# A ring of twelve probability slots, and other moments for the steps of two attention stages

### What is the reference?

```python
# x, ctx: [8, 512, 256], 16 heads of 16 columns
x = layernorm(x + window_attn(x))        # each query sees itself and the 63 keys before it
x = layernorm(x + cross_attn(x, ctx))    # rotary q and k; all 512 keys, with a mask
x = layernorm(x + ffn(x))                # 8 experts, one a token (argmax of the router), 256-704-256, silu
# both attentions: softmax(q @ k.T / 4) @ v per head, then an output projection
```

### Which lines change?

The ring of probabilities gets 12 slots in place of 8, all moments in both tables are new, and S1 leads by 5 slots in the self stage (7 before) and by 9 in the cross stage (7 before). The steps and what each computes stay the same.

```diff
@@ -47,7 +47,7 @@
 EPS = 1e-5
 EXPERTS = 8
 MASKED = -1.0e30
-RING_W, RING_P = 3, 8
+RING_W, RING_P = 3, 12
 
 BIAS_HI, BIAS_LO = float(0xEE600000), float(0x000B2800)
 
@@ -75,54 +75,54 @@
 
 AT = (
     dict(
-        FK=(-8.54, -7.5, -5.82, -1.48, -0.22, 7.86, 9.38, 15.35,),
-        FQ=(-10.56, -10.18, -8.35, -5.4, 1.09, 4.75, 7.89, 19.89,),
-        SP=(-42.83, -32.6,),
-        PV=(17.15, 20.59, 23.22, 27.47, 31.96, 34.09, 37.24, 40.42,),
-        OE=(21.11, 27.78, 36.24, 40.07,),
-        MN=(2.18, 8.27, 17.98, 24.94,),
-        TO=(24.31, 31.59, 39.25, 43.6,),
-        MT=(5.95, 9.96, 20.85, 29.91,),
-        HQ=(-30.58, -23.91, -18.08, -14.51,),
-        PQ=(-27.66, -22.77, -18.05, -14.43,),
-        HK=(-24.91, -20.4, -16.51, -14.34,),
-        PK=(-24.5, -18.53, -16.08, -12.72,),
-        TP=(45.82, 47.71,),
-        HO=(49.24, 53.15,),
-        OU=(49.54, 53.29,),
-        LN=(51.19, 54.46, 59.73, 60.7, 66.03, 66.06, 66.62, 68.59, 68.64, 68.66, 68.96, 69.07, 69.6, 70.55, 71.34,
-            73.06,),
-        LD=(-57.89,),
-        LR=(44.43,),
+        FK=(-8.02, -7.94, -7.1, -3.32, -0.74, -0.17, 14.35, 18.98,),
+        FQ=(-9.05, -8.78, -3.43, -0.73, 1.35, 1.68, 11.98, 15.92,),
+        SP=(-41.58, -34.71,),
+        PV=(20.81, 20.99, 26.59, 29.94, 31.19, 36.82, 38.2, 41.85,),
+        OE=(22.42, 29.82, 36.91, 41.61,),
+        MN=(2.11, 10.76, 18.12, 27.02,),
+        TO=(24.53, 35.16, 39.85, 44.59,),
+        MT=(4.98, 12.91, 20.97, 29.28,),
+        HQ=(-28.59, -22.64, -20.55, -15.83,),
+        PQ=(-28.26, -20.83, -20.28, -15.54,),
+        HK=(-24.94, -20.63, -16.27, -15.12,),
+        PK=(-22.66, -20.62, -16.2, -13.78,),
+        TP=(46.54, 47.71,),
+        HO=(48.54, 50.42,),
+        OU=(48.62, 50.47,),
+        LN=(48.82, 51.17, 52.44, 61.2, 61.28, 61.54, 61.63, 62.04, 63.34, 63.66, 69.63, 70.48, 72.01, 72.73, 73.95,
+            74.66,),
+        LD=(-53.02,),
+        LR=(44.98,),
     ),
     dict(
-        FK=(-12.76, -10.84, -2.67, -0.28, 3.13, 18.07, 29.77, 47.87,),
-        FQ=(-15.45, -4.54, -0.67, 3.51, 4.36, 5.12, 38.66, 41.89,),
-        PV=(22.05, 26.83, 33.44, 33.82, 39.81, 43.37, 45.28, 50.88, 55.12, 57.15, 61.91, 65.66, 69.78, 75.2, 81.35,
-            81.6,),
-        OE=(35.84, 50.94, 65.61, 84.46,),
-        SP=(-68.3, -64.19,),
-        XT=(-66.82, -62.55,),
-        MN=(9.34, 24.8, 41.78, 57.6,),
-        TO=(48.29, 53.13, 71.27, 88.23,),
-        MT=(11.86, 26.85, 43.61, 59.08,),
-        HQ=(-56.45, -45.65, -39.68, -32.15,),
-        PQ=(-56.14, -45.04, -39.67, -32.14,),
-        HK=(-48.21, -43.68, -36.31, -27.52,),
-        PK=(-48.02, -43.13, -34.82, -25.95,),
-        TP=(95.19, 95.73,),
-        HO=(98.58, 105.67,),
-        OU=(100.84, 111.29,),
-        LN=(103.84, 113.85, 115.52, 119.55, 119.75, 120.45, 121.06, 121.61, 123.63, 124.3, 126.25, 127.66, 130.79,
-            131.44, 132.07, 133.35,),
-        RX=(137.09, 137.68,),
-        LG=(141.42,),
-        LD=(-76.17,),
-        LR=(100.36,),
+        FK=(-10.68, -9.74, -7.59, 0.48, 3.49, 25.52, 31.66, 36.94,),
+        FQ=(-17.04, -15.36, -13.02, -7.39, 5.93, 21.69, 23.24, 23.84,),
+        PV=(25.16, 27.96, 35.9, 35.91, 40.77, 42.75, 52.62, 54.43, 58.6, 60.1, 65.9, 67.72, 71.28, 74.32, 83.45,
+            83.98,),
+        OE=(38.01, 54.36, 69.66, 83.19,),
+        SP=(-73.23, -62.9,),
+        XT=(-60.87, -60.72,),
+        MN=(8.47, 23.47, 41.39, 57.01,),
+        TO=(50.1, 69.22, 72.52, 95.24,),
+        MT=(10.74, 27.97, 43.98, 58.91,),
+        HQ=(-55.34, -50.06, -46.9, -34.02,),
+        PQ=(-55.26, -48.55, -42.95, -34.01,),
+        HK=(-51.44, -48.39, -42.62, -25.93,),
+        PK=(-50.07, -46.93, -40.81, -25.9,),
+        TP=(97.4, 97.84,),
+        HO=(102.44, 110.35,),
+        OU=(109.2, 112.29,),
+        LN=(110.21, 117.02, 122.88, 123.01, 123.05, 124.59, 126.09, 128.65, 133.21, 135.01, 136.99, 137.77, 139.05,
+            140.97, 148, 153.79,),
+        RX=(157.98, 161.38,),
+        LG=(190.27,),
+        LD=(-75.83,),
+        LR=(99.2,),
     ),
 )
 
-LEAD = (7, 7)
+LEAD = (5, 9)
 
 
 BATCHES = 2 * BATCH
```

### What does the profiler show before the change?

How to read it: one execution, slowest core, us unless ns; L and a number is a source line. 1 busy time by engine, 2 the same in 40 slices (tenths; PEclk the granted TensorE clock), 3 DMA queues, 4 the chain that set the end, 5 groups by cost and what they waited for, 6 DMA issues and landing times. The chain is left out here.

```text
span 1389.9 us, 27845 instructions
## 1 busy us (share of the span) xinstructions
PE 1278.8 (92%) x8637; PEld 836.0 (60%) x8638; DVE 969.1 (70%) x3196; ACT 739.5 (53%) x1533; POOL 629.9 (45%) x1105
## 2 busy tenths in 40 slices
PE   6999999899878999999999999998639999999996
PEld 5777777677655545555555555543426666666664
DVE  5788888888647888787878787875244555555554
ACT  3667766577445777777777787866102111111110
POOL 4677776576976453545463636200011222222331
PEclk8899999899869999999999999998559999999997
DMA  1011011102201101010101111000194000000010
GB/s 61 18 59 49 18 33 49 49 4 63 71 2 32 32 17 47 17 48 18 46 32 32 33 33 32 2 33 17 50 366 148 29 28 30 26 28 28 27 33 6
DMA packets 42792, 60.72 MB, mean 44 GB/s; under 512 B 3917, under 2 KB 31183, under 8 KB 42672
## 3 DMA queue, kind: packets, MB, share of 16 engines
q1 hardware_dynamic: 38928, 49.89, 11.0%
q0 software_dynamic: 3744, 9.31, 2.2%
HBM read 45.56 MB, written 13.50 MB: 42 GB/s over the span
## 5 line engine op out<-in xcount | busy, mean ns | idle before, releaser
L684 ACT ACTIVATE probs<-att_s 128x512 f32<-128x512 f32 (+2 forms) x768 | 394.0, 554 | 150.4 <-PE att_s L593 66.8
L785 DVE TENSOR_REDUCE row_max<-att_s 128x1 f32<-128x512 f32 x512 | 334.0, 684 | 95.0 <-PE att_s L569 92.6
L569 PE MATMUL att_s<-kp,qp 64*128 64x512 f32 x512 | 210.6, 471 | 2.2 <-DVE row_max L785 2.1
L593 PE MATMUL att_s<-qp,kp 64*128 64x512 f32 x512 | 201.4, 466 | 11.4 <-DMA qp<-less_rows 9.1
L625 PE MATMUL att_po<-probs,vx 128*17 128x512 f32 (+2 forms) x2048 | 190.0, 473 | 10.8 <-POOL probs L887 10.7
L792 DVE CUSTOM_DVE_ANT_0 att_s<-att_s,band 128x192 f32<-128x192 f32 x512 | 169.2, 382 | 36.3 <-PE att_s L575 34.5
L593 PEld LDWEIGHTS att_s<-qp,kp 64*128 64x128 f32 x512 | 81.5, 187 | 122.8 <-ACT probs L684 81.9
L883 POOL TENSOR_SCALAR_AFFINE_SELECT probs<-probs 128x256 f32<-128x256 f32 x256 | 108.0, 422 | 73.9 <-ACT probs L684 73.5
L1177 ACT ACTIVATE moe_xT<-moe_x 128x256 f32<-128x256 f32 x39 | 15.0, 384 | 216.7 <-PE moe_x L1126 216.7
L1365 POOL DMA_INDIRECT moe_xg<-x_dram,moe_now x39 | 41.2, 1056 | 191.2 <-DVE moe_y L1307 188.0
L1165 PE MATMUL moe_d<-moe_wd,moe_hT 128*128 x468 | 117.8, 394 | 3.7 <-issue 3.7
(11 more groups left out here) (180 smaller groups left out, 2562.4 us busy)
## 6 DMA issues: line engine op xcount, KB each, us to landing
x_dram<-y SPq DMA_DIRECT2D x16, 512.0 KB, 2.9
moe_wg<-in_gate_w SPq DMA_DIRECT2D x8, 704.0 KB, 7.7
moe_wu<-in_up_w SPq DMA_DIRECT2D x8, 704.0 KB, 9.5
moe_wd<-in_down_w SPq DMA_DIRECT2D x8, 640.0 KB, 9.6
kv_raw<-in_xT SPq DMA_DIRECT2D x8, 512.0 KB, 3.8
qp<-less_rows SPq DMA_DIRECT2D x256, 4.0 KB
y<-in_x SPq DMA_DIRECT2D x8, 512.0 KB, 3.6
kv_raw<-in_ctxT SPq DMA_DIRECT2D x8, 512.0 KB, 3.8
```

Of the source, the lines that this page charges most:

```text
L569: last = pe.matmul(out, qp[mine, pair, j * P:(j + 1) * P], kp[mine, pair, :], start=True, stop=True, tile_position=(mine.start, 0))
L593: last = pe.matmul(out, kp[mine, pair, j * P:(j + 1) * P], qp[mine, pair, :], start=True, stop=True, tile_position=(mine.start, 0))
L684: act.activation(out, in_, ACT.Exp, scale=SCALE).then_inc(probs_ready[kind], 1)
L785: dve.reduce_max(row_max[:, g % 2, c, j:j + 1], s1[:, i % 2, :], axis=AX.X)\
```

### What were the times without the change?

| | before |
|---|---|
| time, median of 3 | 1391.01 us |
| the profiled execution: time, span | 1391.66 us, 1389.9 us |
| mean granted clock of TensorE | 0.938 |
| TensorE matmul busy | 1278.8 us (92%) |
| VectorE, ScalarE, GpSimd busy | 969.1, 739.5, 629.9 us |

### Did it help?

Slower: a run takes 2.8% more time than it did.

The changed kernel takes 1426.53 us (median of 4, 1423.51 to 1433.39) against 1390.38 us before. The ratio is 1.0279, 95% interval 1.0238 to 1.032: 36 us slower. The profiled execution took 1427.86 us, with a span of 1426.1 us.

The account below looks back on a forecast made before the run. TensorE was taken to set the time where the schedule acts. The terms summed as 1391 - 1.6 - 5 - 4 - 3 + 1 = 1378 us; the forecast was 1379 us, range 1358 to 1396 us.

Parts of the forecast that it names:

- The clock was to recover somewhat around the change of stage: Change from self to cross batches: the granted clock, 0.74 there, recovers somewhat around the shortened GpSimd wait, gaining 4 us.
- The smallest distance from the transpose of the maxima to its S2: Self batches: this distance grows from 2.05 to 2.7 slots, 0.9 us against 6.3 us of DMA waits, gaining 3 us.
- Fewer breaks of the stream of 64-row tiles: Self batches: slots holding something other than scores go from 21 to 20, at about 0.2 us a break, gaining 1.6 us.
- PV, coming later behind GpSimd's masks: PV's smallest distance behind the last masked S2 grows from 1.4 to 2.85 slots, taking back 5 of 10.7 us waiting.
- Two such distances shrink in the cross stage: Cross batches: two of four transpose-to-S2 distances shrink from over 4.4 to about 4.0 slots, costing 1 us.
- The way to end slower that was named: Self batches: norm, store and reload get 8.4 us, not 12; VectorE waits 1.5 us each, clock falls: about 1400 us.

### Why was the prediction wrong?

The change widened the ring of probabilities from 8 to 12 slots and rearranged every step of the self and cross attention. I forecast 1379 us, 12 us faster; it is 36 us slower, 1426.5 against 1390.4 us.

The main cause is TensorE's granted clock in the self stage. Batches 0 to 6 went from 313.3 to 341.4 us, 28.1 of the 36 us, while the mean clock there went from 0.97 to 0.89. In the new order the third group's first S2 (the scores that use the maxima) waits 0.93 us for those maxima behind short transposes, and in six of those seven batches the clock then stayed at half for 6.8 to 13.7 us. Two runs show that it is this. With the transpose of those maxima moved ahead by 1.5 slots, and nothing else, the kernel took 1410.6 us, and the self batches 319.1 us at a clock of 0.98, though TensorE was idle nearly as long as without the move (24.4 and 25.4 us). So the clock is about 22 of the 28.1 us in these executions; the 5.8 us that stay are waiting, as TensorE was idle 18.8 us in the kernel before. With four matmuls of 512 columns, whose result nobody uses, put into that wait in each batch the kernel took 1416.5 us: more work, less time. The rest is smaller. Cross batches 8 to 14 lost 18.7 us (13.7 us of busy time, 5.0 us of idle time) and the start and the tail gave 11.0 us back. With the cross moments and lead alone undone the kernel still took 1422.6 us, so net they are about 4 us of it.

What half clock costs can be read from two batches of the kernel before: cross batch 11 took 67.4 us at 1.00, and batch 12, with 3.4 us at half clock and the same matmuls, 68.9 us. That is 0.44 us for each us at half clock, or 30 us for the 68 us that the changed kernel has more; TensorE's busy time grew by 31.5 us. The Trainium skill's page "TensorE: Matmul & The Clock Gate", section "HAM oscillation — how this bites in real kernels", reckons the extra time as the throttled time times (1 - 1.2/2.4), a half; the estimate by that page is 34 us. The trace agrees nearly, with 0.44 in place of 0.5.

Point by point:

- The clock was to recover somewhat around the change of stage, for 4 us. This is the step that failed, and its sign. At the change of stage itself the clock fell from 0.76 to 0.67, with TensorE idle 11.5 us in place of 15.6, and batch 7 took as long as before (78.6 and 78.5 us). And the sum had no term for the clock inside the batches, where the loss is: a wait of 1.03 us right behind 16 PV matmuls left it at 1.00 before, one of 0.93 us behind short transposes was followed by 0.50, and in the cross stage 0.50 followed 16 matmuls of 8 columns with TensorE busy all the time. What decides between a wait with a fall and one without isn't shown: the first group's waits of 1.2 to 1.3 us had none.
- The smallest distance from the transpose of the maxima to its S2 was to grow from 2.05 to 2.7 slots, for 3 us. Wrong: the DMA wait went from 6.3 to 15.3 us between 120 and 480 us. The prediction looked at the smallest of the four distances alone, but in the new order all four are 2.7 to 3.1 slots, where the second group's was 6.0. And a slot was taken as 1.4 us, but it is as long as the matmuls that stand in it: in one batch of the kernel before eight slots took 9.3 to 12.5 us, 1.2 to 1.6 us each. Where S2 waits it starts about 4.7 us after that transpose in both kernels (4.68 and 4.70 us in batch 2): transpose, copy, four DMA issues and their landing. Before, S2 of the second group came 9.3 us after its transpose and that of the third 5.2, without a wait for the maxima; in the new order the first, third and fourth groups have less work than 4.7 us there, so three wait, where two did.
- Fewer breaks of the stream of 64-row tiles were to give 1.6 us. The direction was right and more than counted: in the order in which TensorE's matmuls start, the changes between 64-row and 128-row ones went from 298 to 280 in batches 0 to 6 and from 505 to 493 in 8 to 14. No gain can be seen from them beside the clock, and the 0.2 us for each rested on no row.
- PV, coming later behind GpSimd's masks, was to give 5 us. Its waits are 10.8 us after 10.7: the longest single one grew from 4.2 to 6.9 us at the change of stage. GpSimd is busy 61.81 us of 78.6 there, so a later PV probably only moves the wait; no run tests it. The ring of 12 alone on the kernel before changed nothing (ratio 1.0006).
- Two such distances shrink in the cross stage, which was to cost 1 us. Batches 8 to 14 did become longer, by 18.7 us, but not by this, so the sign was luck: the wait for the maxima fell from 6.2 to 2.0 us, and S1 (the scores of which VectorE takes the maxima) waits for VectorE instead, 6.1 us after 0.8. TensorE's waits (us in total, times, longest) of the kernel before from 435 to 913.1 us, and of the changed one from 459.6 to 956.4 us:

```profile
PE att_s L593 <- DMA qp<-less_rows: 6.2, 9, 1.0
...
PE att_s L569 <- DVE row_max L785: 0.8, 1, 0.8
```

```profile
PE att_s L569 <- DVE row_max L785: 6.1, 7, 1.0
PE att_s L593 <- DMA qp<-less_rows: 2.0, 3, 0.9
```

  A steady batch went from 67.4 to 71.9 us. Two falls of the clock would be 3.0 us of it at 1.5 us each, and idle time is 0.6 us; 0.9 us stay open. The falls follow the norm's last step and the router logits. With both places filled or split the falls went in batches 11 and 12, but the kernel took 1428.2 us, so how much of the cross stage's loss is the clock isn't shown. Moving both steps made it 1455.5 us.
- The way to end slower that was named had a wait in each self batch with the clock falling after it, about 1400 us. That kind of loss is what happened, but not there: it was to be VectorE's wait for the residual behind a shorter norm chain, and VectorE waits for that load once, 1.1 us.

### What carries over to other kernels?

When the order of work on TensorE is rearranged, look at each short wait together with the matmuls ahead of it: behind a wait of about 1 us with short transposes ahead of it the clock stayed at half for up to 13.7 us, which at 0.44 is an estimated 6 us, and waits as long right behind a block of 16 PV matmuls cost no clock. Such a block is no sure guard: in the run that moved the router logits behind 16 PV matmuls the clock still fell for 3.4 us. So try the move or the filling, and read the granted clock again. Measure the distance from a producer to its consumer in us of the work that stands between them, not in schedule slots, and hold it against the fixed latency of the chain (here 4.7 us). A sum that prices waits and changes of shape but not the clock can call a worse order better, as here.

### What did the runs show of the hardware?

- The granted clock fell with TensorE busy without a gap: in the changed kernel's cross stage it was busy 3.40 of 3.40 us at 1.00, with 16 matmuls of 8 columns among 28, and the next stretch was at 0.51.
- Added matmuls made the kernel faster: with 28 more in self batches 0 to 6, whose result nobody uses, these batches took 12.9 us less and the kernel 10.0 us less.
- In the four profiled executions with the changed self stage left as it is the falls lay partly elsewhere each time (about 53 to 75 us at half clock), but batches 0 to 6 took 338.6 to 343.2 us; the two runs that treated the light stretch, at 319.1 and 328.5 us, lie clear of that.
